# A state-space block on TensorE: the order of the within-chunk products and the products with the entering states

## What was changed

`chunk(t, j)` is split in two. `within_chunk(t, j)` issues the six own products of chunk j. `from_state(t, j)` issues the six products with the state that enters chunk j. A turn now issues the own products of all four chunks in one run and then the state products of chunks 1 to 3 in one run. The number and shapes of the products are the same. The waits on `state_ready` and `spread_ready` stand ahead of the state products only. The PSUM start flag is set on chunk 0 alone, whose first product in a bank opens the bank for all four chunks; the other chunks' own products write with start=False. `y_psum` is still raised four times in a turn.

```diff
-            def chunk(t, j):
+            def within_chunk(t, j):
                 pe.wait_ge(mt_ready, J * t + j + 1)
                 pe.wait_ge(by_dve["xt"], count("xt", t, j))
+                if j == 0 and t > 0:
+                    pe.wait_ge(yy_ready, KD * t)
+                for m in range(KD):
+                    for i in range(2):
+                        h = 2 * m + i
+                        last = pe.matmul(ps_y[i * HP:(i + 1) * HP, m, j * P:(j + 1) * P], dtx[:, j, h * HP:(h + 1) * HP],
+                                         seg[:, NH * j + h, :], start=j == 0, stop=j == 0, tile_position=(0, i * HP),
+                                         skip_group_check=True)
                 if j == 0:
-                    if t > 0:
-                        pe.wait_ge(yy_ready, KD * t)
-                else:
-                    pe.wait_ge(state_ready, (J - 1) * t + j)
-                    pe.wait_ge(spread_ready, (J - 1) * t + j)
+                    last.then_inc(y_psum, 1)
+
+            def from_state(t, j):
+                pe.wait_ge(state_ready, (J - 1) * t + j)
+                pe.wait_ge(spread_ready, (J - 1) * t + j)
                 for m in range(KD):
-                    for w in range(2 if j > 0 else 1):
-                        for i in range(2):
-                            h = 2 * m + i
-                            dst, at = ps_y[i * HP:(i + 1) * HP, m, j * P:(j + 1) * P], (0, i * HP)
-                            if w == 0:
-                                last = pe.matmul(dst, dtx[:, j, h * HP:(h + 1) * HP], seg[:, NH * j + h, :],
-                                                 start=True, stop=j == 0, tile_position=at)
-                            else:
-                                here = slice(i * DS, (i + 1) * DS)
-                                last = pe.matmul(dst, state[here, j - 1, m, :], spread_c[here, j - 1, m, :],
-                                                 start=False, stop=True, tile_position=(i * DS, i * HP))
+                    for i in range(2):
+                        here = slice(i * DS, (i + 1) * DS)
+                        last = pe.matmul(ps_y[i * HP:(i + 1) * HP, m, j * P:(j + 1) * P], state[here, j - 1, m, :],
+                                         spread_c[here, j - 1, m, :], start=False, stop=True,
+                                         tile_position=(i * DS, i * HP), skip_group_check=True)
                 last.then_inc(y_psum, 1)
...
                     for j in range(J):
-                        chunk(t, j)
+                        within_chunk(t, j)
+                    for j in range(1, J):
+                        from_state(t, j)
```

## What the kernel has to compute

```python
dt = jax.nn.softplus(dt + dt_bias)
dA = jnp.exp(dt * -jnp.exp(A_log))
dtx = dt[..., None] * xs

def step(hprev, inp):
    dA_t, dtx_t, B_t, C_t = inp
    hn = hprev * dA_t[:, :, None, None] + dtx_t[..., None] * B_t[:, None, None, :]
    return (hn, jnp.einsum('bhps,bs->bhp', hn, C_t))
_, ys = jax.lax.scan(step, h0, ...)
y = ys.swapaxes(0, 1) + D_skip[None, None, :, None] * xs
y = y.reshape(Bb, L, D_INNER) * jax.nn.silu(z)
y = y * jax.lax.rsqrt((y * y).mean(-1, keepdims=True) + EPS) * ssm_norm_w
x = x + jnp.einsum('bli,di->bld', y, out_proj_w)
```

## Baseline

| what | value |
|---|---|
| measured time, median of 3 | 2166.76 us |
| profiled execution, first to last instruction (the span) | 2137.2 us |
| TensorE (PE) busy | 1949.3 us (91%) |
| PE weight loads (PEld) busy | 1227.5 us (57%) |
| VectorE (DVE) busy | 1140.4 us (53%) |
| ScalarE (ACT) busy | 739.9 us (35%) |
| GpSimd (POOL) busy | 426.2 us (20%) |
| mean granted TensorE clock | 0.938 of full speed |
| chunk products L2031 and L2035, first to last start | 976.7 to 1319.5 us |
| stretch 1018 to 1068 us (one turn) | PE 49.24, DVE 40.25, ACT 27.72 us busy of 50 |

### One profiled run, no edit

How to read it: one execution, slowest core, us unless ns; L and a number is a source line. 1 busy time by engine, 2 the same in 40 slices (tenths; PEclk the granted TensorE clock), 3 DMA queues, 4 the chain that set the end, 5 groups by cost and what they waited for, 6 DMA issues and landing times. The chain is left out here.

```text
span 2137.2 us, 28059 instructions
## 1 busy us (share of the span) xinstructions
PE 1949.3 (91%) x10067; PEld 1227.5 (57%) x10075; DVE 1140.4 (53%) x2776; ACT 739.9 (35%) x1248; POOL 426.2 (20%) x567
## 2 busy tenths in 40 slices
PE   4998629999999999879999998799999999999997
PEld 2343523344444544445666665465558888888886
DVE  5798567676667665456877785347322222222221
ACT  1434102544555455544556553121111111111111
POOL 5200111120222021111111111100551222222222
PEclk9988558999999999978999999699999999999999
DMA  2610002111111111000000000200222322122321
GB/s 63 223 50 0 0 18 81 53 52 53 45 53 53 52 45 52 1 31 6 6 6 6 11 6 1 100 1 1 77 95 61 69 60 59 32 62 61 69 38 18
DMA packets 68748, 94.75 MB, mean 44 GB/s; under 512 B 15386, under 2 KB 57662, under 8 KB 66337
## 3 DMA queue, kind: packets, MB, share of 16 engines
q1 hardware_dynamic: 52482, 77.19, 11.2%
q0 software_dynamic: 16128, 15.76, 4.3%
HBM read 54.96 MB, written 39.47 MB: 44 GB/s over the span
## 5 line engine op out<-in xcount | busy, mean ns | idle before, releaser
L1020 DVE TENSOR_REDUCE row_max<-c_ps_m 128x1 f32<-128x512 f32 x384 | 253.1, 686 | 113.8 <-PE c_ps_m L1190 108.5
L1368 ACT ACTIVATE e<-c_ps_s 128x512 f32<-128x512 f32 x384 | 216.5, 596 | 222.2 <-PE c_ps_s L1206 221.5
L2667 DVE TENSOR_TENSOR e_f<-e_ps_u,e_gate 128x512 f32<-128x512 f32 x120 | 83.0, 692 | 271.2 <-ACT e_gate L2949 179.1
L2468 POOL DMA_INDIRECT out<-m_o,m_row_of x80 | 125.7, 1571 | 282.0 <-issue 252.9
L2884 PE MATMUL e_ps_o<-m_w,e_f 128*128 128x192 f32 x960 | 162.6, 326 | 0.9 <-DVE e_f L2667 0.9
L1190 PE MATMUL c_ps_m<-c_kT,qT 96*128 96x512 bf16 x384 | 150.4, 398 | 10.7 <-DVE row_max L1020 10.0
L2884 PEld LDWEIGHTS e_ps_o<-m_w,e_f 128*128 128x128 f32 x960 | 158.1, 190 | 3.3 <-DVE e_f L2667 1.3
L1206 PE MATMUL c_ps_s<-qT,c_kT 97*128 97x512 bf16 x384 | 145.2, 389 | 12.7 <-ACT e L1368 5.3
L2949 ACT ACTIVATE e_gate<-e_ps_g 128x512 f32<-128x512 f32 x120 | 71.6, 597 | 242.3 <-PE e_ps_g L2858 162.3
L2852 PE MATMUL e_ps_g<-m_xT,m_w 128*128 128x256 f32 x480 | 129.6, 392 | 1.0 <-DVE h L2499 1.0
L2852 PE MATMUL e_ps_u<-m_xT,m_w 128*128 128x256 f32 x480 | 123.2, 379 | 0.0
(11 more groups left out here) (458 smaller groups left out, 3725.2 us busy)
## 6 DMA issues: line engine op xcount, KB each, us to landing
dealt<-x SPq DMA_DIRECT2D x8, 1290.0 KB, 15.1
m_x<-dealt SPq DMA_DIRECT2D x40, 258.0 KB, 2.7
spread<-parts SPq DMA_DIRECT2D x24, 384.0 KB, 2.3
qT<-spread SPq DMA_DIRECT2D x144, 64.0 KB, 2.4
c_kT<-spread SPq DMA_DIRECT2D x144, 64.0 KB, 2.5
m_w<-in_w13e SPq DMA_DIRECT2D x8, 1152.0 KB, 5.2
m_w<-in_w2e SPq DMA_DIRECT2D x8, 576.0 KB, 6.2
out<-h SPq DMA_DIRECT2D x8, 384.0 KB, 4.6
```

The lines of the kernel that those rows point to most:

```text
L1020: dve.tensor_reduce(row_max[:, n // J, n % J:n % J + 1], ps_m[:, n % 2, :], AX_X, ALU.max)\
L1368: act.activation(e[:, n % LIVE_E, :], ps_s[:, n % 2, :], ACT.Exp, scale=QSCALE).then_inc(e_ready, 1)
L2468: pool.indirect_dma_start(out=out_rows, out_offset=bass.IndirectOffsetOnAxis(ap=row_of[:, n % 2, r:r + 1], axis=0), in_=o[:, n % 2, r, :], ...
L2667: dve.tensor_tensor(fe[:, n % 2, 2 * i:2 * i + 2, :], ps_ue[:, q % 2], gate_e[:, q % 2], ALU.mult)\
```

## Forecast, written ahead of the run

The prediction took VectorE's own work to set the pace from the first projections to the normed rows' transposes. Gains of 1.4 + 5 x 0.38 + 2.4 = 5.7 us gave 2161.2 us, range 2155.5 to 2165.5 us.

## Measured

Run time stayed within half a per cent, down by 0.36%.

The changed kernel takes 2160.56 us (median of 20 runs, 2151.96 to 2170.66) where the kernel before takes 2167.84 us (median of 20, 2158.52 to 2182.24). The ratio is 0.9964 with a 95% interval from 0.9948 to 0.9980: 7.3 us faster by the medians, 4.3 to 11.3 us by the interval.

What follows compares the result with a forecast made beforehand.

Steps and rivals of the forecast that it cites:

- the last turn: Turn 7, with no next sequence to prepare: VectorE idles 5.17 us, so the whole 2.4 us was to come through.
- What a change of tile shape costs: TensorE's chunk products: 0.15 us per change, 16 fewer changes, so 2.4 us less in each of eight turns.
- Off the critical path: Middle turns: VectorE's 0.41 us idle before reading the products is the most that such a turn can give.
- the wait for the gated result: TensorE in middle turns: the saving beyond VectorE's idle time was to turn into this wait.
- five middle turns: Middle turns left from 8.6 us of waits in all turns, each counted in the sum at 0.38 us.
- Turn 0: First turn: VectorE idles 1.44 us before reading the products, counted as a gain of 1.4 us.
- The sum: Whole kernel: 1.4 + 5 x 0.38 + 2.4 = 5.7 us, or 0.26%, faster.
- The strongest case against: TensorE's new waits lower the clock in full-clock turns: about 2.5 us a turn, near 2175 us; slower had chance 0.05.

## Afterwards

### Why the prediction was right, and which of its terms were too small

**The main cause.** The changed kernel is faster because VectorE no longer waits for the products of the chunks, except in the last turn, where it waits 2.77 us instead of 5.17 us. TensorE's block of these products fell from 7.27 to 4.88 us, but VectorE could use only the first 0.5 us of that in a turn that also prepares the next sequence. VectorE's first read of the result follows its first instruction on the projection of dt, early in the turn, by 9.47 us instead of 9.96 us, and six such intervals together lost 2.70 us. The last turn, where VectorE has nothing else to do, lost the full 2.40 us (42.12 to 39.72 us).

**What a change of tile shape costs.** The changed kernel issues the own products of all chunks and then the products with the states, so that the shape changes less often. The prediction took 0.15 us for each change between 128x64 and 64x64 tiles, and a block of 4.9 us with 2 changes in place of 18. The trace shows 4.88 us. With the products grouped by chunk, 6 changes, the block took 5.48 us, again 0.15 us for each. This step was right: three orders of the same products lie on one line.

**Off the critical path.** The prediction said that a middle turn can give no more than VectorE's idle time. That was right. With 1.97 us of extra products put into every turn of the changed kernel, the middle turn grew by only 0.09 us; with 3.93 us it grew by 2.05 us. The break lies at a block of about 6.76 us. With VectorE's read moved about 4 us ahead, the change from the old order to the new one brought 15.0 us (2215.87 to 2200.89 us) instead of 7.3 us. The prediction named the wait for the gated result as the place where the rest would go; that was the smaller part. In a middle turn TensorE waits 0.2 us there and 1.5 us at the output products, for a bank that VectorE still has to read.

**The size of a middle turn, and how many there are.** The prediction took five middle turns at 0.38 us, 1.9 us in all; the traces show 2.70 us over six intervals. Both the size and the count were too small. The 0.38 us lie under the 0.41 us that its own rows show, with no reason given. The idle time of 0.41 us was counted from the end of the instruction ahead, but two instructions of VectorE that follow without a wait overlap: the read now starts 0.12 us after the start of its 0.21 us predecessor, and in the kernel before it started 0.61 us after it, so 0.49 us was to be had. And the list of waits named seven, one of turn 0, five middle ones and the last; the starts show that the remaining middle turn stood just as far behind (9.96 us from dt to VectorE's read in all six). One interval gave only 0.19 us: VectorE's chain came 0.3 us later in that turn (9.79 us from dt to the read, against 9.47), which the wait for TensorE had covered before.

**Turn 0.** The prediction took 1.4 us. From dt of the next sequence to VectorE's first read of the products it went from 12.30 to 9.83 us, but part of that is the clock: the granted clock over this stretch was 0.82 before and 1.00 after, and VectorE's longest wait for a conv input was 2.4 us before and 1.5 us after. In the run with the products grouped by chunk, whose granted clock there was 0.78 and whose longest such wait is 2.4 us as well, it is 10.77 us, so the order of the products itself gives 1.53 us.

**The sum.** 1.5 + 2.7 + 2.4 = 6.6 us, against 5.7 us predicted and 7.3 us measured (4.3 to 11.3 us by the interval). The sum was short by 0.9 us of what the traces of the block show; the other 0.7 us lies far inside the scatter. That the predicted 2161.2 us stands so near to 2160.56 us is in part luck: the prediction started from 2166.76 us, the median of three runs, where twenty give 2167.84 us, and a start 1.1 us too low made up for most of a gain that was 1.7 us too small. Its own sum gives 2166.76 - 5.7 = 2161.1 us.

**The clock.** The strongest case against, new waits of TensorE that lower the clock in the middle turns, did not come about: the granted clock stayed at 1.00 from 974.54 to 1265.50 us although TensorE waits about 2 us in a turn. The price is real, though. With VectorE's read moved ahead, TensorE waited 2.8 us at one place in each of four turns that were read; in one of them the clock fell from 1.00 to 0.50 within this wait, and that turn, with a mean of 0.93, took 52.25 us, where one with the same wait that stayed at 1.00 took 50.40 us. So a longer wait made a fall possible and not certain. In the last turn of the changed kernel the lower level (0.50, that is 1.2 GHz) came at another place. The output products ran at it for longer:

```profile
1309.64 2.82 PE L2048 MATMUL d_ps_w<-ident,yy 128*128 128x128 f32 x12 [4.47 <-DVE yy L1759]
1312.25 5.50 PE L2060 MATMUL d_ps_w<-w_out,yy 128*128 128x192 f32 x24
...
1364.83 0.33 PE L2701 MATMUL e_ps_ts<-ident,e_x 128*128 128x128 f32 x1
```

(kernel after, TensorE's timeline; the lines of the kernel before:)

```profile
1324.28 2.67 PE L2045 MATMUL d_ps_w<-ident,yy 128*128 128x128 f32 x12 [4.47 <-DVE yy L1759]
1326.75 4.63 PE L2057 MATMUL d_ps_w<-w_out,yy 128*128 128x192 f32 x24
...
1379.47 0.33 PE L2696 MATMUL e_ps_ts<-ident,e_x 128*128 128x128 f32 x1
```

5.50 against 4.63 us, and further on 1.4 us in all; but the full clock also came back earlier in the next stage, and its transposes at 1364.83 and 1379.47 us both start 59.61 us after the last turn's first read of the products. In this pair of executions nothing of the 5.10 us gained between the turns had been lost there; that the two shifts cancel is luck of this pair as far as the runs show.

The Trainium skill, "TensorE: Matmul & The Clock Gate", section "What's actually happening", says that a gate between the PLL and the array sets the clock by how busy TensorE has been, with 2.4 GHz as the busy level. The trace agrees in that 0.50 and 1.00 are the levels seen, with 0.50 after idle stretches of 4.5 and 5.5 us in the last turn.

### What to carry to other kernels

Group products by tile shape: the saving on TensorE is the number of changes avoided times the price of one, and two rows of a timeline give that price. Before hoping for it in the time, look at the engine that reads the result and measure its idle time in front of that read, turn by turn, from instruction start to instruction start; beyond it the saving only turns into a wait of TensorE. An engine that is busy for 98% of a turn, as TensorE was, need not be the one that sets its length: add work to it and see whether the turn grows.

### What the runs showed of the hardware that was not expected

- A busy share of 98% did not make TensorE the engine that sets the turn. With the own products of chunk 0 issued four times over it was busy for 286.39 of 291.30 us of the middle turns, and a turn was only 0.09 us longer than without these 1.97 us of work.
- Quads of the 64x64 tiles and of the 128x64 tiles cost nearly the same in a long run: 2.11 us for 9 and 2.77 us for 12, 0.23 us each with one change of shape counted in.
- The stage behind the block took from 240.8 to 292.7 us in seven profiled executions with the same instructions in it. TensorE's own list accounts for most of it: in the 240.8 us it waited 2.5 us, and in the 292.7 us (products grouped by chunk) 37.8 us, 18.4 us of it put down to ScalarE's e_gate, and it was busy for 15.6 us more at a granted clock of 0.89 against 0.97. What those waits were for stays open; this is why the spans of two profiled executions of this kernel were not compared.
